# Double-buffered tile loads, stores on a second queue, and shorter wait lists in a two-layer fused kernel

## The edit

Every stage gets two input buffers, and the load of tile t+1 is issued at the start of tile t. Stores go out on ScalarE's DMA queue, with a semaphore of their own (`sdma`). The default wait list no longer contains the semaphores of SyncE's loads and of the stores; who needs one names it in `extra`. In the statistics the squares overwrite the bf16 copies, and wait for the matmuls that read these. Columns of constants are loaded on GpSimd's queue. The scratch tile `t1c` of l3 is replaced by `ln.t1`. The core of the diff, with l2b as the example of a stage:

```diff
-ENGS = ("tensor", "vector", "scalar", "gpsimd", "sync", "gdma")
+ENGS = ("tensor", "vector", "scalar", "gpsimd", "sync", "gdma", "sdma")
+COMPUTE_LANES = ("tensor", "vector", "scalar", "gpsimd", "gdma")
...
-    def op(self, eng, fn, dma=False, after=None):
-        key = "gdma" if (eng == "gpsimd" and dma) else eng
+    def op(self, eng, fn, dma=False, after=None, extra=None):
+        if extra:
+            if after is None:
+                after = {e: self.val[e] for e in COMPUTE_LANES}
+            after = dict(after)
+            for k2, v2 in extra.items():
+                after[k2] = max(after.get(k2, 0), v2)
+        key = eng
+        if dma:
+            key = {"gpsimd": "gdma", "scalar": "sdma"}.get(eng, eng)
         if after is None:
-            after = dict(self.val)
+            after = {e: self.val[e] for e in COMPUTE_LANES}
+        if dma:
+            after = dict(after)
+            after[key] = max(after.get(key, 0), self.val[key])
...
-    def pipe(self, n, stages, guard=2):
-        start = self.now()
+    def pipe(self, n, stages, guard=2, extra=None):
+        start = {e: self.val[e] for e in COMPUTE_LANES}
+        if extra:
+            for k2, v2 in extra.items():
+                start[k2] = max(start.get(k2, 0), v2)
...
     # LNScratch.stats
-        b.op("scalar", copies)
+        b.op("scalar", copies, extra=first)
         b.mm(self.psS[:, :n], [(cst["ones"][:, :], self.xb[:, c, :n]) for c in range(nch)])
+        psS_mark = b.val["tensor"]
...
-                last = e.activation(self.sq[:, c, :n], self.xb[:, c, :n], AF.Square, bias=0.0, scale=1.0)
+                last = e.activation(self.xb[:, c, :n], self.xb[:, c, :n], AF.Square, bias=0.0, scale=1.0)
...
-        b.op("scalar", squares, after={"scalar": b.val["scalar"]})
-        b.mm(self.psQ[:, :n], [(cst["ones"][:, :], self.sq[:, c, :n]) for c in range(nch)])
+        b.op("scalar", squares, after={"scalar": b.val["scalar"], "tensor": psS_mark})
+        b.mm(self.psQ[:, :n], [(cst["ones"][:, :], self.xb[:, c, :n]) for c in range(nch)])
...
     # emit_l2b
+    def load(t):
+        if 0 <= t < NTILE:
+            b.op("sync", lambda e, t=t: e.dma_start(
+                out=xt[t % 2][:, :, :], in_=d["s1"][:, :, t * TT:(t + 1) * TT]), dma=True,
+                extra={"sdma": sd0})
+            b.op("sync", lambda e, t=t: e.dma_start(
+                out=ht[t % 2][:, :, :], in_=d["hq"][:, :, t * TT:(t + 1) * TT]), dma=True)
+            ldm[t] = b.val["sync"]
+    load(0)
     for t in range(NTILE):
-        lo = t * TT
-        b.op("sync", lambda e, lo=lo: e.dma_start(out=xt[:, :, :], in_=d["s1"][:, :, lo:lo + TT]), dma=True)
-        b.op("sync", lambda e, lo=lo: e.dma_start(out=ht[:, :, :], in_=d["hq"][:, :, lo:lo + TT]), dma=True)
+        load(t + 1)
+        x = xt[t % 2]
+        h = ht[t % 2]
+        ex = {"sync": ldm[t]}
+        if t - 1 in stm:
+            ex["sdma"] = stm[t - 1]
         b.pipe(8, [
...
-        ])
+        ], extra=ex)
...
-        b.op("sync", lambda e, lo=lo: e.dma_start(out=d["s2"][:, :, lo:lo + TT], in_=Ft[:, :, :]), dma=True)
+        b.op("scalar", lambda e, t=t: e.dma_start(out=d["s2"][:, :, t * TT:(t + 1) * TT], in_=Ft[:, :, :]), dma=True)
+        stm[t] = b.val["sdma"]
```

More of the change, by code:

```diff
@@ L218, in load_w @@
     b.op("gpsimd", lambda e: e.dma_start(out=w[:, :, :, :], in_=dram_ap[:, :, :, :]),
-         dma=True)
+         dma=True, extra={"sdma": b.val["sdma"], "sync": b.val["sync"]})
     return w
@@ L224, in load_cols @@
     t = b.sbuf(name, [128, n], dtype)
-    b.op("sync", lambda e: e.dma_start(out=t[:, :], in_=dram_ap[:, :]), dma=True)
+    b.op("gpsimd", lambda e: e.dma_start(out=t[:, :], in_=dram_ap[:, :]), dma=True,
+         extra={"sdma": b.val["sdma"], "sync": b.val["sync"]})
     return t
@@ L232, in __init__ @@
         self.cst = cst
+        self.nn = n
         self.xb = b.sbuf("ln_xb", [128, NCHUNK, n], BF16)
-        self.sq = b.sbuf("ln_sq", [128, NCHUNK, n], BF16)
         self.m = b.sbuf("ln_m", [128, n], F32)
@@ L237, in __init__, with mkcomp, stats @@
         self.t1 = b.sbuf("ln_t1", [128, n], F32)
-        self.t2 = b.sbuf("ln_t2", [128, n], F32)
-        self.A2 = b.sbuf("ln_A2", [128, n], F32)
+        self.t2 = None
+        self.A2 = None
         self.psS = b.psum("ln_psS", [128, n], F32)
         self.psQ = b.psum("ln_psQ", [128, n], F32)
-    def stats(self, x_chunks, n, nch=NCHUNK, comp=False):
+    def mkcomp(self, n):
+        if self.A2 is None:
+            self.t2 = self.b.sbuf("ln_t2", [128, self.nn], F32)
+            self.A2 = self.b.sbuf("ln_A2", [128, self.nn], F32)
+    def stats(self, x_chunks, n, nch=NCHUNK, comp=False, first=None):
         b, cst = self.b, self.cst
+        if comp:
+            self.mkcomp(n)
         def copies(e):
@@ L440, in emit_l1a @@
     ld = b.sbuf("ld_s", [64, 1], F32)
-    b.op("sync", lambda e: e.dma_start(out=ld[:, :], in_=d["ldecay"][:, :]), dma=True)
+    b.op("gpsimd", lambda e: e.dma_start(out=ld[:, :], in_=d["ldecay"][:, :]), dma=True,
+         extra={"sdma": b.val["sdma"], "sync": b.val["sync"]})
     fr = b.sbuf("fr_s", [64, 1], F32)
-    b.op("sync", lambda e: e.dma_start(out=fr[:, :], in_=d["freq"][:, :]), dma=True)
+    b.op("gpsimd", lambda e: e.dma_start(out=fr[:, :], in_=d["freq"][:, :]), dma=True,
+         extra={"sdma": b.val["sdma"], "sync": b.val["sync"]})
     flag = load_cols(b, "flag_s", d["flag"], 1)
     wcp = b.sbuf("wcp", [64, 64], BF16)
-    b.op("gpsimd", lambda e: e.memset(wcp[:, :], 0.0))
+    b.op("gpsimd", lambda e: e.memset(wcp[:, :], 0.0),
+         extra={"sdma": b.val["sdma"], "sync": b.val["sync"]})
     for h in range(4):
@@ L449, in emit_l1a @@
         b.op("gpsimd", lambda e, o=o, h=h: e.dma_start(
-            out=wcp[o:o + 16, o:o + 16], in_=d["coupT"][h, :, :]), dma=True)
+            out=wcp[o:o + 16, o:o + 16], in_=d["coupT"][h, :, :]), dma=True,
+            extra={"sdma": b.val["sdma"], "sync": b.val["sync"]})
     eg = emit_eig_tables(b, cst, ld, fr)
@@ L453, in emit_l1a @@
     egs = mk_eig_scratch(b, TT)
-    xt = b.sbuf("xt", [128, NCHUNK, TT], F32)
+    xt = [b.sbuf("xt0", [128, NCHUNK, TT], F32), b.sbuf("xt1", [128, NCHUNK, TT], F32)]
     y1 = b.sbuf("y1", [128, NCHUNK, TT], F32)
@@ L468, in emit_l1a @@
     psBi = b.psum("psBi", [64, TT], F32)
-    b.op("gpsimd", lambda e: e.memset(carryA[:, :], 0.0))
+    b.op("gpsimd", lambda e: e.memset(carryA[:, :], 0.0),
+         extra={"sdma": b.val["sdma"], "sync": b.val["sync"]})
+    ldm = {}
+    stm = {}
+    sd0 = b.val["sdma"]
+    def load(t):
+        if 0 <= t < NTILE:
+            b.op("sync", lambda e, t=t: e.dma_start(
+                out=xt[t % 2][:, :, :], in_=d["xs"][:, :, t * TT:(t + 1) * TT]), dma=True,
+                extra={"sdma": sd0})
+            ldm[t] = b.val["sync"]
+    load(0)
     for t in range(NTILE):
-        lo = t * TT
-        b.op("sync", lambda e, lo=lo: e.dma_start(
-            out=xt[:, :, :], in_=d["xs"][:, :, lo:lo + TT]), dma=True)
-        ln.stats(lambda c: xt[:, c, :], TT, comp=True)
+        load(t + 1)
+        x = xt[t % 2]
+        ln.stats(lambda c, x=x: x[:, c, :], TT, comp=True, first={"sync": ldm[t]})
         for c in range(NCHUNK):
-            b.op("vector", lambda e, c=c: e.tensor_sub(y1[:, c, :], xt[:, c, :], ln.m[:, :]))
+            b.op("vector", lambda e, c=c, x=x: e.tensor_sub(y1[:, c, :], x[:, c, :], ln.m[:, :]),
+                 extra=({"sdma": stm[t - 1]} if (c == 0 and t - 1 in stm) else None))
             b.op("vector", lambda e, c=c: e.tensor_mul(ln.t1[:, :], y1[:, c, :], ln.A2[:, :]))
@@ L507, in emit_l1a @@
         ])
-        b.op("sync", lambda e, lo=lo: e.dma_start(
-            out=d["x1"][:, :, lo:lo + TT], in_=y1[:, :, :]), dma=True)
+        b.op("scalar", lambda e, t=t: e.dma_start(
+            out=d["x1"][:, :, t * TT:(t + 1) * TT], in_=y1[:, :, :]), dma=True)
+        stm[t] = b.val["sdma"]
     b.pop()
@@ L523, in emit_l1b @@
     ln = LNScratch(b, N, cst)
-    x1t = b.sbuf("x1t", [128, NCHUNK, N], F32)
-    xst = b.sbuf("xst", [128, NCHUNK, N], F32)
+    x1t = [b.sbuf("x1t0", [128, NCHUNK, N], F32), b.sbuf("x1t1", [128, NCHUNK, N], F32)]
+    xst = [b.sbuf("xst0", [128, NCHUNK, N], F32), b.sbuf("xst1", [128, NCHUNK, N], F32)]
     xn2b = b.sbuf("xn2b", [128, NCHUNK, N], BF16)
@@ L529, in emit_l1b, with load @@
     ps1 = b.psum_pair("ps1", [128, N], F32)
+    ldm = {}
+    stm = {}
+    sd0 = b.val["sdma"]
+    def load(t):
+        if 0 <= t < NT:
+            b.op("sync", lambda e, t=t: e.dma_start(
+                out=x1t[t % 2][:, :, :], in_=d["x1"][:, :, t * N:(t + 1) * N]), dma=True,
+                extra={"sdma": sd0})
+            b.op("sync", lambda e, t=t: e.dma_start(
+                out=xst[t % 2][:, :, :], in_=d["xs"][:, :, t * N:(t + 1) * N]), dma=True)
+            ldm[t] = b.val["sync"]
+    load(0)
     for t in range(NT):
[L531 to L534, removed]
+        load(t + 1)
+        x1 = x1t[t % 2]
```

(135 more changed lines are left out.)

## The program it belongs to

```python
x = x + _layernorm(_L0_attn_ref(_layernorm(x), ...))   # eigenstate recurrence, gate, MLP 1024-4096-1024
x = x + _layernorm(_L0_ffn_ref(_layernorm(x), ...))    # silu(x wg) * (x wu), then wd, hidden 3072
x = x + _layernorm(_L1_attn_ref(_layernorm(x), ...))   # token mixing, k, v, r, decaying sum over time, wo
x = x + _layernorm(_L1_ffn_ref(_layernorm(x), ...))    # low rank: u1, v1, gelu, u2, v2
return x                                               # x is (4, 8192, 1024) f32
```

## Where the time went without the edit

| what | value |
|---|---|
| time, median of 2 runs | 11057.74 us (11000.3 to 11115.18) |
| time of the profiled execution | 10980.79 us |
| its span on the slowest core | 10979.3 us |
| busy: PE / DVE / ACT | 4147.4 / 2925.1 / 1866.8 us |
| DVE instructions | 4692, of which 864 inside pipes (counted from the code) |
| tile loads and stores, count x median us to landing | 1,112 us (l1a 9 x (8.5 + 8.0), l1b 18 x (5.3 + 5.2 + 5.1), l2a 9 x (7.8 + 11.1), l2b 9 x (7.8 + 13.1 + 7.8), l3 9 x (7.8 + 7.2), l4 8 x (7.8 + 7.2)) |

### Profiler output for the unedited kernel

How to read it: one execution, slowest core, us unless ns; L and a number is a source line. 1 busy time by engine, 2 the same in 40 slices (tenths; PEclk the granted TensorE clock), 3 DMA queues, 4 the chain that set the end, 5 groups by cost and what they waited for, 6 DMA issues and landing times.

```text
span 10979.3 us, 82075 instructions; the slowest of 8 cores (10898.8 to 10979.3 us)
## 1 busy us (share of the span) xinstructions
PE 4147.4 (38%) x20209; PEld 2062.4 (19%) x20418; DVE 2925.1 (27%) x4692; ACT 1866.8 (17%) x3457; POOL 17.1 (0%) x57
## 2 busy tenths in 40 slices
PE   0222222444444444466554434133333333224333
PEld 0000002333333333122222111011111111101001
DVE  2334331212212221112221121233333433322222
ACT  0111111222222212111110111011111111123323
POOL 0000000000000000000000000000000000000000
PEclk8555556777776666777777666566666666667667
DMA  0000022000000000210113112200000000010000
GB/s 18 31 31 16 31 46 58 24 24 20 16 24 24 24 24 25 64 39 20 39 39 81 54 62 73 46 16 16 16 16 16 4 12 16 16 50 16 31 31 23
DMA packets 200212, 336.19 MB, mean 31 GB/s; under 512 B 5440, under 2 KB 116288, under 8 KB 197568
## 3 DMA queue, kind: packets, MB, share of 16 engines
q1 hardware_dynamic: 196512, 279.02, 7.3%
q0 software_dynamic: 3232, 51.91, 2.7%
HBM read 262.24 MB, written 120.59 MB: 35 GB/s over the span
## 4 chain that ended last, share of the span: by engine, by line
PE 34%; DVE 24%; issue 14%; DMA 13%; ACT 10%; DVEq 4%; another core or an unknown queue 1%; ACTq 0%; SPq 0%; POOL 0%; POOLq 0%
PE ps1a L176 10%; PE ps1b L176 9%; DVEq L129 4%; ACT ln_sq L257 3%; ACT ln_xb L249 3%; DMA xt<-s_t 3%; DVE ln_A L273 2%; PE ln_psQ L140 2%; PE ps2a L176 2%; PE ps2b L176 2%; PE ps41a L176 1%; PE psKb L176 1%; PE psKa L176 1%; PE psRa L176 1%; PE psRb L176 1%
## 5 line engine op out<-in xcount | busy, mean ns | idle before, releaser
L140 PE MATMUL ln_psS<-ln_xb,c_ones 128*128 128x512 bf16 (+1 forms) x750 | 269.4, 535 | 2944.2 <-ACT ln_xb L249 2942.9
L262 DVE TENSOR_SCALAR ln_m<-ln_psS 128x512 f32<-128x512 f32 (+1 forms) x97 | 57.5, 593 | 3366.7 <-PE ln_psQ L140 3366.7
L140 PEld LDWEIGHTS ln_psS<-ln_xb,c_ones 128*128 128x128 bf16 x776 | 98.9, 136 | 3098.1 <-issue 3085.5
L176 PE MATMUL ps1a<-xn2b,w_s 128*128 128x256 bf16 x2304 | 328.7, 290 | 468.4 <-DVE xn2b L538 462.1
L176 PE MATMUL ps1a<-ht,wd_s 128*128 128x512 bf16 x848 | 211.4, 407 | 589.2 <-DMA ht<-hq_t 588.1
L176 PE MATMUL psKa<-mixk,wk_s 128*128 128x512 bf16 x283 | 83.0, 443 | 908.3 <-DVE mixr L685 908.0
L249 ACT ACTIVATE ln_xb<-xt 128x512 bf16<-128x512 f32 x280 | 149.4, 618 | 1430.2 <-DMA xt<-s_t 1062.1
L257 ACT ACTIVATE ln_sq<-ln_xb 128x512 bf16<-128x512 bf16 (+1 forms) x776 | 352.6, 539 | 9.2 <-ACT ln_xb L249 0.4
L549 DVE TENSOR_TENSOR ao<-ao,x1t 128x256 f32<-128x256 f32 x144 | 61.3, 426 | 1092.8 <-ACT ao L547 1092.8
L176 PE MATMUL ps1a<-y2b,wg_s 128*128 128x512 bf16 x846 | 230.2, 417 | 245.5 <-DVE y2b L583 244.4
L176 PE MATMUL ps1b<-xn2b,w_s 128*128 128x256 bf16 x2304 | 321.4, 286 | 2.7
(11 more groups left out here) (258 smaller groups left out, 6614.6 us busy)
## 6 DMA issues: line engine op xcount, KB each, us to landing
xt<-s_t SPq DMA_DIRECT2D x35, 2048.0 KB, 7.8
hq_t<-ht SPq DMA_DIRECT2D x9, 3072.0 KB, 11.1
ht<-hq_t SPq DMA_DIRECT2D x9, 3072.0 KB, 13.1
xt<-xs SPq DMA_DIRECT2D x9, 2048.0 KB, 8.5
x_t<-y SPq DMA_DIRECT2D x9, 2048.0 KB, 8.0
x1t<-x_t SPq DMA_DIRECT2D x18, 1024.0 KB, 5.3
xst<-xs SPq DMA_DIRECT2D x18, 1024.0 KB, 5.2
s_t<-ao SPq DMA_DIRECT2D x18, 1024.0 KB, 5.1
```

The lines of the kernel that those rows point to most:

```text
L140: last = e.matmul(ps_ap, l, r, start=(i == 0), stop=(i == n - 1))
L176: last = e.matmul(ps_ap, l, r, start=(i == 0), stop=(i == n - 1))
L262: b.op("vector", lambda e: e.tensor_scalar(self.m[:, :n], self.psS[:, :n], inv, None, ALU.mult))
```

## Forecast, written ahead of the run

The kernel was taken as one serial chain, tile loads and stores included, with DMA holding 13%. Terms: -905 - 250 + 465 + 60 + 30 = -600 us, from 11,058 to about 10,450 us; range 10,200 to 10,720 us.

## Timing with the edit

The kernel after takes 10,104.4 us (median of 11 runs, 10,053.99 to 10,250.36) against 11,040.78 us (median of 10) before.

What follows compares the result with a forecast made beforehand.

Steps and rivals of the forecast that it cites:

- tile transfers off the chain: Tile loads and stores of all stages leave the serial chain: about 905 us less, after charging layer 2's second half 12 us for 8 tiles.
- one wait less in the default lists: Default wait lists lose the sync semaphore: about 0.07 us saved on about 3,800 serial DVE operations, an estimated 250 us.
- psS in the chain: In the statistics, squares wait for the psS matmuls: 5.6 us for 61 wide, 3.4 us for 36 narrow, 465 us added.
- psQ slower: In the statistics, psQ matmuls, now after a pause, may also run like psS: some 60 us more.
- issuing stores from ScalarE: Issuing 71 stores from ScalarE's queue may cost 30 us.

## Afterwards

### Why the direction was right and the size too small

The main cause of the outcome: the tile transfers left the serial chain. With loads and stores put back in turn, and everything else as changed, the kernel loses 882 us (10,921 against 10,039 us, shortest median span of a die), as much as the whole change gained (845 us, from 10,884 us). Of the other two parts, which nearly cancel, the shorter wait lists gave 326 us and the squares on top of their input cost 363 us.

| term | forecast | measured |
|---|---|---|
| tile transfers off the chain | -905 | -882 |
| one wait less in the default lists | -250 | -326 |
| psS in the chain, psQ slower | +465 and +60 | +363 together; the traces split it into 323 and 40 |
| issuing stores from ScalarE | +30 | not measured alone; with all three rows above undone the kernel is 17 us below the kernel before, so no cost is seen |
| sum | -600 | -845, measured on the change itself |

- *Transfers, 905 us.* Right to 23 us, also in its exception: in the second half of layer 2 the first matmul waits for the store of the tile before, charged with 12 us, and the chain shows 11.73 us there. Loads and stores now collide (12.4 instead of 7.8 us for a load), but a tile takes 105 us in that stage, and inside a stage nothing else waits for them.
- *The statistics, 465 us for psS.* This step failed most. The squares now wait for the eight psS matmuls (sums of the tile over the features), and I took these as 8 x 0.631 us, the median duration of one, 5.6 us with the start. Matmuls overlap: in the chain after the change the eight take 3.3 to 3.6 us, 0.42 to 0.45 us apiece, just what the row of psQ in the profile before (3.59 us for eight) would have told. ScalarE waited 323 us for psS in 97 statistics, and a kernel with the squares in a tile of their own won back 363 us, what psQ lost included. The Trainium skill ("TensorE: Matmul & The Clock Gate", section "Wait — 56ns, not 53.3ns?") puts back-to-back matmuls of 512 columns 426.7 ns apart at 1.2 GHz; the 0.42 to 0.45 us of the traces, at granted clocks of 0.56 and 0.50, lie close to it.
- *The pause before psQ (sums of the squares), 60 us.* The direction was right, the size about 40 us: PE is now idle while ScalarE squares, and psQ then runs at a granted clock of 0.50, 3.59 us for eight; with psS beside the squares it was seen at 1.00, 1.90 us, though not in every tile. Before the change some tiles had had the one and some the other. Over the kernel the psQ matmuls were busy 283.4 us after the change, and 243.2 us with the squares in a tile of their own.
- *Wait lists, 250 us.* This step was too small too. The price per DVE operation was right, 0.07 us, and 3,828 of them make 268 us. But I counted DVE alone. With one wait that is always met put back into the lists, the kernel was 326 us slower, and its chain shows the start of psS after the copies go from 0.35 to 0.45 us and ScalarE's pause between its last eviction and the copies from 0.19 to 0.25 us. That the other 58 us all fall on TensorE and ScalarE is inferred from one tile, not counted over the kernel. The Trainium skill ("Perfetto Trace Analysis", section "Identifying Dependency Chains") says that an instruction that waits on several engines may have wait instructions put in front of it; the evenly spaced small pieces before each DVE operation agree, and the page gives no price.
- *Issuing stores from ScalarE, 30 us.* No cost is seen, and the count was off: the kernel issues 62 stores and not 71 (9 + 18 + 9 + 9 + 9 + 8 over the stages).
- *The range, 10,200 to 10,720 us.* The mis-sized terms erred to the same side, 162 us for the statistics, 76 us for the wait lists and 30 us for ScalarE's issues, and the 23 us of the transfers did not make up for it. That alone would not have left the range: 11,058 - 845 is 10,213 us. The other 109 us lie in the two times, not in the mechanism: the starting value 11,058 us, a median of two runs, stands 174 us above the shortest median span of a die before (10,884 us), while 10,104 us stands only 65 us above that of the kernel after (10,039 us). The median of the kernel before was 11,041 us in one larger set of runs and 11,165 us in another; the prediction did not allow for such a spread, and that part of the miss is chance.

### What to carry to other kernels

In a chain where each operation waits for the one before, every transfer costs its whole landing time, and a second buffer was worth nearly their sum here (882 us measured, 905 us counted), even though each transfer got slower by sharing; check at each stage which instruction waits for the old store. Price a group of matmuls by the distance from start to start, or by the time that a like group holds the chain, never by count times duration: here eight matmuls of 0.631 us took 3.3 to 3.6 us together. A wait that is always met was not free either: multiply its price by every operation of the chain on every engine.

### What was not expected of the hardware

A wait that is already met cost about 0.07 us on DVE, 0.06 us on ScalarE and 0.10 us on TensorE (the last two read in one tile), and one such wait in the default lists made 326 us, 3.2% of the kernel. The Trainium skill ("VectorE: DVE Perf Modes", section "The DRAIN you can't avoid") reports that a semaphore after each of eight DVE copies cost nothing extra. That is one semaphore against none; here it is a sixth wait against five, which moved the step of dependent DVE operations from 1.00 to 1.07 us.

Reusing the input's tile for the squares, which only saves memory, cost 363 us, some 40 us of it in psQ matmuls that ran slower after PE had stood idle. The kernel without it, 9,676 us by the shortest median span of a die, was the shortest of all that were run.
